# A gated graph network on one core: three more ranks turned by the transposing transfer, norm batches of four and two

## The chip, the cores and the metric

The kernel runs on 1 core of one Trainium2 chip. The metric is the time of one execution on the device in microseconds. The profile is of one execution with its own time.

## What is computed

64 graphs of 128 nodes with 128 channels go through five layers of a gated graph network and a residual layer norm:

```python
A = (adj != 0)
h = x
for l in range(5):
    m = einsum('bnd,de->bne', h, weight[l])
    agg = einsum('bij,bid->bjd', A, m)
    gi, gh = agg @ w_ih.T + b_ih, h @ w_hh.T + b_hh      # three gates each
    r, z = sigmoid(i_r + h_r), sigmoid(i_z + h_z)
    n = tanh(i_n + r * h_n)
    h = (1 - z) * n + z * h
y = x + h * mask
out = (y - mean(y)) / sqrt(var(y) + 1e-5)
```

## The kernel before

Four graphs make a tile of 128 channels by 512 columns, so there are 16 tiles and 80 steps (tile, layer). The steps stand in a fixed order: five lanes of three tiles, and one tile that is spread over the lanes. The program of each engine is one loop over slots s = 0 to 79. The state `hT` of a tile is scaled and lies as channels by nodes. It is cast to an fp16 high and low half (`h_parts`), and a transposing transfer on SyncE's queue (`to_nodes`, L322) lays these out as nodes by channels (`h_nodes`) for the aggregation.

In slot s the engines do, in this order:

- TensorE: `P_r` from the state (three matmuls), `P_hn` (three; waits for `t` of slot s - 1), `P_r` from the aggregate (three; waits for `g_lo`), the aggregate of step s + 1, `P_z` from the state (waits for the z sigmoid of step s - 1), `P_in` (waits for the state of step s - 2), `P_z` from the aggregate.
- ScalarE: z sigmoid of step s - 1 (L528), tanh of step s - 1 (L542), the cast of the state of step s + 3 (L558), r sigmoid of step s (L537), `g_hi` of step s + 1 (L549), then what is listed for the slot: `split_up`, `unscale`.
- VectorE: `minus_change` of step s - 1 (L674), statistics (0, 1) if listed, first part of a chain entry, `reset_hidden` (`t_sb`, L689), `aggregate_low` (`g_lo`, L700), second part of a chain entry, `candidate` (L695), `new_state` of step s - 1 (h, L681), then `split_down`, `join_down`, statistics (2, 3), third part of a chain entry.
- GpSimd: `keep_part` of step s - 1 (`e_sb`, z times state, L1003), `state_low` of step s + 3 (`h_parts`, L1011), then `join_up`, `residual` (L1040) and `normalize` (L1046) as listed.

A finished tile has a rank, 0 to 15, in the order in which the tiles finish. Ranks 0 to 4 finish at steps 20 to 24, ranks 5 to 10 at steps 49 to 54, ranks 11 to 15 at steps 75 to 79. The state of a finished tile must be turned to nodes by channels, unscaled, added to `nodes` (the input x), and normalized. Two ways of turning are in use:

- By transfer (ranks below `BY_TRANSFER`): ScalarE and VectorE copy the upper and lower 16-bit halves of the words to `split` (`split_up`, `split_down`), a transposing transfer on SyncE's queue turns them into `halves`, GpSimd and VectorE put them together in `plain` two slots later (`join_up`, `join_down`). Both copies wait for the last state of their tile.
- By TensorE (`turn`, L408): four fp32 transposes into a PSUM bank, which `unscale` reads.

The layer norm takes `bn_stats` of a rank (L780), then for a batch of ranks (`NORM_BATCHES`) a chain of 12 small VectorE stages on all columns of the batch, each waiting for the stage before, which gives `rstd` and `shift`. `CHAIN` lists which stages stand in the three parts of a slot: `slot: (batch, part 1, part 2, part 3)`. Stage 0 is three instructions. `normalize` is one GpSimd instruction for each graph, and `NORMALIZE` lists how many a slot holds. The last two batches are normalized behind the loop.

Of the kernel before, what the change touches and what calls it, by code (L numbers as in the profile page):

```python
# [31 lines left out]
def gated_graph_layers(  # L32
# [51 lines left out]
    def done(step):  # L84

        return step + 1
# [20 lines left out]

    SPLIT_UP = {24: 0, 27: 1, 30: 2, 33: 3, 36: 4, 51: 5, 54: 6, 57: 7}  # L110
    BY_TRANSFER = 8
    TURN = {62: 8, 64: 9, 66: 10}
    TURN_EARLY = {77: 11, 78: 12, 79: 13}
    UNSCALE = {63: (8, (0, 1, 2, 3)), 65: (9, (0, 1, 2, 3)), 67: (10, (0, 1, 2, 3))}
    for _slot, _rank in SPLIT_UP.items():
        UNSCALE[_slot + 4] = (_rank, (0, 1))
        UNSCALE[_slot + 5] = (_rank, (2, 3))
    UNSCALE_LATE = {77: 11, 78: 12, 79: 13}
    RESIDUAL = {30: 0, 33: 1, 36: 2, 39: 3, 42: 4, 57: 5, 60: 6, 63: 7, 64: 8, 66: 9, 68: 10, 78: 11, 79: 12, 80: 13}
    STATS = {31: 0, 34: 1, 37: 2, 40: 3, 43: 4, 58: 5, 61: 6, 64: 7, 65: 8, 67: 9, 69: 10}  # L120


    NORM_BATCHES = [(0, 5), (5, 8), (8, 11), (11, 14), (14, 16)]
    NORM_BATCH_OF = [b for b, (r0, r1) in enumerate(NORM_BATCHES) for _ in range(r0, r1)]
    CHAIN = {44: (0, (), (0, 1), ()), 45: (0, (), (2, 3), ()), 46: (0, (), (4, 5), ()), 47: (0, (), (6, 7), ()),
# [4 lines left out]
    CHAIN_STAGES = 12  # L130

    ROOTED = len(NORM_BATCHES) - 2
    ROOTED_STAGES = 8
    NORMALIZE = {}
    _counts = {50: 3, 51: 3, 52: 3, 53: 1, 54: 3, 55: 1, 56: 3, 57: 1, 58: 2,
               71: 3, 72: 3, 73: 3, 74: 3, 75: 3, 76: 3, 77: 3, 78: 2, 79: 1}
    _next = 0
    for _slot, _count in _counts.items():
        NORMALIZE[_slot] = range(_next, _next + _count)
# [16 lines left out]
    with ctx:  # L156
# [107 lines left out]
        def graph(ap, b):  # L264
            return ap[:, b * N:(b + 1) * N]
# [28 lines left out]
        def turn_bank(rank):  # L294

            return {12: P_agg[0], 14: P_agg[1], 15: P_agg[0]}.get(rank, P_T)
# [4 lines left out]
        def _(sp):  # L301
# [48 lines left out]
            for s in range(END + 1):  # L350
                if s - 1 in SPLIT_UP:
                    turn_halves(SPLIT_UP[s - 1])
                if s < 3:
# [21 lines left out]
        def _(pe):  # L375
# [22 lines left out]
            def turn(rank):  # L398
                t = RANKED[rank]
                pe.wait_ge(s_h, done(FINAL[t]))  # L400
                if rank == BY_TRANSFER:
                    pe.wait_ge(s_peaks, len(BATCHES))
                elif rank in (12, 14):
                    pe.wait_ge(s_glo, done(STEPS - 2 if rank == 12 else STEPS - 1))
                else:
                    pe.wait_ge(s_unscaled, {13: 12, 15: 13}.get(rank, rank))
                for b in range(PER_TILE):
                    mm = nc.tensor.transpose(graph(turn_bank(rank), b), graph(hT[t], b), ident[:, :])  # L408
                mm.then_inc(s_T, 1)
# [12 lines left out]
            def slot(s):  # L422
                b, l = buf(s), LAYER[s]
                h = hi(h_parts[b]), lo(h_parts[b])
                g = g_hi[s % 2][:, :], g_lo[s % 2][:, :]
                def r_state():
                    pe.wait_ge(s_hlo, done(s))
                    if s >= 1:
                        pe.wait_ge(s_rsig, done(s - 1))
                    three_pass(P_r, gate(whh_hi, GR), gate(whh_lo, GR), *h, True, False)  # L430

                def n_state():
                    if s >= 1:
                        pe.wait_ge(s_t, done(s - 1))
                    three_pass(P_hn, gate(whh_hi, GN), gate(whh_lo, GN), *h, True, True).then_inc(s_hn, 1)

                def z_state():
                    if s >= 1:
                        pe.wait_ge(s_zsig, done(s - 1))
                    three_pass(P_z, gate(whh_hi, GZ), gate(whh_lo, GZ), *h, True, False)  # L440

                def r_aggregate():
                    if TILE[s] == 0:
                        pe.wait_ge(s_ulo, l + 1)
                    pe.wait_ge(s_glo, done(s))
                    three_pass(P_r, gate(u_hi[l], GR), gate(u_lo[l], GR), *g, False, True).then_inc(s_r, 1)

                def n_aggregate():
                    if s == 1:
                        pe.wait_ge(s_peaks, 4)  # L450
                    if s >= 2:
                        pe.wait_ge(s_h, done(s - 2))
                    three_pass(P_in[s % 2], gate(u_hi[l], GN), gate(u_lo[l], GN), *g, True, True).then_inc(s_in, 1)

                def z_aggregate():
                    three_pass(P_z, gate(u_hi[l], GZ), gate(u_lo[l], GZ), *g, False, True).then_inc(s_z, 1)

                r_state()
                if s < RAMP:
                    if s == 1:  # L460
                        spread(P_in[1], 3)
                        pe.wait_ge(s_peaks, 3)
                    if s >= 1:
                        aggregate(s)
                    n_state()
                    z_state()
                    r_aggregate()
                    if s == RAMP - 1:
                        aggregate(s + 1)
                    n_aggregate()  # L470
                    z_aggregate()
                else:
                    n_state()
                    r_aggregate()
                    if s + 1 < STEPS:
                        aggregate(s + 1)
                    if s in TURN_EARLY:
                        turn(TURN_EARLY[s])
                    z_state()
                    n_aggregate()  # L480
                    z_aggregate()
                if s in FOLD:
                    pe.wait_ge(s_ulo, FOLD[s])
                    fold(P_T, FOLD[s])
                if s in SPREAD:
                    if SPREAD[s] == 4:
                        pe.wait_ge(s_ulo, LAYERS)
                    else:
                        pe.wait_ge(s_peaks, SPREAD[s])
                    spread(P_T, SPREAD[s])  # L490
                if s in TURN:
                    turn(TURN[s])

            pe.wait_ge(s_eye_bf, 1)
            spread(P_hn, 0)
# [26 lines left out]
        def _(act):  # L522
# [60 lines left out]
            def unscale(rank, graphs):  # L583
                t = RANKED[rank]
                if rank < BY_TRANSFER:
                    act.wait_ge(s_join_up, rank + 1)
                    act.wait_ge(s_join_down, rank + 1)
                    turned = plain[rank % 2]
                else:
                    act.wait_ge(s_T, rank - BY_TRANSFER + 1)  # L590
                    turned = turn_bank(rank)
# [8 lines left out]
            def root(batch):  # L600

                r0, r1 = NORM_BATCHES[batch]
                c = slice(r0 * PER_TILE, r1 * PER_TILE)
# [17 lines left out]
            for s in range(STEPS):  # L621
# [16 lines left out]
                if s in START:  # L638
                    scaled_start(START[s])
                if s in SPLIT_UP:  # L640
                    split_up(SPLIT_UP[s])
                if s in UNSCALE:
                    unscale(*UNSCALE[s])
                if s in UNSCALE_LATE:
# [5 lines left out]
            nc.scalar.activation(tables[:, :], warm[:, :], ACT.Sqrt)  # L650
            root(len(NORM_BATCHES) - 2)
            for rank in range(TAIL_RANK, TILES):
                if rank == NORM_BATCHES[-1][0]:
                    root(len(NORM_BATCHES) - 1)
                act.wait_ge(s_rstd, NORM_BATCH_OF[rank] + 1)
# [14 lines left out]
        def _(dve):  # L670
# [93 lines left out]
            def finish(rank, graphs):  # L764
                t = RANKED[rank]
                dve.wait_ge(s_nodes[t], 16)
                dve.wait_ge(s_T, rank - BY_TRANSFER + 1)
                for b in graphs:
# [155 lines left out]
            for s in range(END):  # L924
# [12 lines left out]
                if s in PEAKS:  # L937
                    peaks_of(P_T, PEAKS[s])
                if s in STATS:
                    row_stats(STATS[s], (0, 1))  # L940
                if s in CHAIN:
# [15 lines left out]
                if s >= 1:  # L957
                    new_state(s - 1)
                if s in SPLIT_UP:
                    split_down(SPLIT_UP[s])  # L960
# [4 lines left out]
                if s in LARGEST:  # L965
                    largest(LARGEST[s])
                if s in STATS:
                    row_stats(STATS[s], (2, 3))
                if s in CHAIN:
# [26 lines left out]
        def _(pool):  # L996
# [64 lines left out]
            for s in range(END + 1):  # L1061
# [13 lines left out]
                if s - 2 in SPLIT_UP:  # L1075
                    join_up(SPLIT_UP[s - 2])
                if s in RESIDUAL:
                    residual(RESIDUAL[s])
                for col in NORMALIZE.get(s, ()):
# [36 lines left out]
```

## Time and profile before

| | |
|---|---|
| median of 3 runs | 384.07 us (383.62 to 654.67) |
| profiled execution | 384.5 us, its span 382.7 us |
| TensorE busy | 359.8 us, 94% of the span |
| VectorE, ScalarE, GpSimd busy | 335.1, 295.3, 255.5 us |
| granted clock of TensorE, mean | 0.984 |

Busy times are sums over the span. The span runs from the first to the last instruction.

### The profile page before, as it was taken

To read this page: it belongs to the slowest core of one execution; us is meant where nothing else is said; L and a number is where in the kernel's file an instruction comes from. 1 tells how busy PE (TensorE), PEld (TensorE's weight loads), DVE (VectorE), ACT (ScalarE), POOL (GpSimd) and SP (SyncE) were. 2 spreads that over 40 slices of the span, in tenths; PEclk is the share of its full clock that TensorE was granted. 3 is DMA by queue.
4 is the path that set the end of the run, shared out by engine and by line. 5 is a ranking of instruction groups with operands and counts; after the bars stand their busy time and mean duration, and the time that the engine had idled before them with its cause. 6 is when DMAs were issued, how large, how long until landed. Compare 5 with 4: busy or idle time off the path is not lost.

```text
span 382.7 us, 6888 instructions
## 1 busy us (share of the span) xinstructions
PE 359.8 (94%) x2147; PEld 184.2 (48%) x2147; DVE 335.1 (88%) x653; ACT 295.3 (77%) x502; POOL 255.5 (67%) x276
## 2 busy tenths in 40 slices
PE   1999999999999999999999999999999999999950
PEld 0544555555555555555555555555555555544530
DVE  6989888889889899999988878999997899998885
ACT  3677777777888788889888886878878887777773
POOL 1895555555565567678657585888876666688673
PEclk9999999999999999999999999999999999999985
DMA  8668655445555756776533222475534332244314
GB/s 237 146 110 180 123 118 119 95 110 111 118 131 130 142 119 138 150 152 137 112 66 74 55 56 57 84 137 110 111 83 76 63 57 57 55 84 111 82 29 137
DMA packets 126644, 40.79 MB, mean 107 GB/s; under 512 B 93072, under 2 KB 126480, under 8 KB 126608
## 3 DMA queue, kind: packets, MB, share of 16 engines
q1 hardware_dynamic: 126080, 40.09, 50.4%
q8 instruction: 17, 0.28, 0.3%
q10 hardware_dynamic: 528, 0.26, 0.2%
q14 instruction: 19, 0.16, 0.1%
HBM read 13.34 MB, written 4.19 MB: 46 GB/s over the span
## 4 chain that ended last, share of the span: by engine, by line
PE 87%; DVE 8%; ACT 2%; issue 1%; DMA 1%; DVEq 0%; SPq 0%; ACTq 0%
PE P_r L377 9%; PE P_r L379 9%; PE P_r L378 9%; PE P_z L379 9%; PE P_z L378 9%; PE P_z L377 9%; PE P_agg L394 4%; PE P_agg L392 4%; PE P_hn L377 4%; PE P_in L378 4%; PE P_in L377 4%; PE P_in L379 4%; PE P_hn L379 4%; PE P_hn L378 4%; DMA w_sb<-in_w_T 1%
## 5 line engine op out<-in xcount | busy, mean ns | idle before, releaser
L1003 POOL TENSOR_TENSOR e_sb<-z_sb,hT 128x512 f32<-128x512 f32 x80 | 101.9, 1273 | 95.6 <-ACT z_sb L528 95.4
L1011 POOL TENSOR_TENSOR h_parts<-hT,h_parts 128x512 f16<-128x512 f32 x79 | 93.3, 1181 | 21.1 <-ACT h_parts L558 19.9
L528 ACT ACTIVATE z_sb<-P_z,bias_rz,scale 128x512 f32<-128x512 f32 x80 | 62.2, 778 | 50.7 <-PE P_z L379 50.5
L689 DVE SCALAR_TENSOR_TENSOR t_sb<-P_hn,scale,r_sb 128x512 f32<-128x512 f32 x80 | 59.8, 748 | 29.9 <-ACT r_sb L537 29.5
L542 ACT ACTIVATE P_in<-P_in,columns_sb,scale 128x512 f32<-128x512 f32 x80 | 59.9, 748 | 12.7 <-DVE P_in L695 12.1
L537 ACT ACTIVATE r_sb<-P_r,bias_rz,scale 128x512 f32<-128x512 f32 x80 | 62.3, 779 | 6.7 <-PE P_r L379 4.8
L674 DVE SCALAR_TENSOR_TENSOR P_in<-z_sb,P_in 128x512 f32<-128x512 f32 x80 | 55.3, 691 | 8.9 <-ACT P_in L542 8.3
L681 DVE SCALAR_TENSOR_TENSOR hT<-P_in,scale,e_sb 128x512 f32<-128x512 f32 x80 | 59.3, 741 | 0.1
L695 DVE TENSOR_TENSOR P_in<-P_in,t_sb 128x512 f32<-128x512 f32 x80 | 55.2, 690 | 0.4
L700 DVE TENSOR_TENSOR g_lo<-P_agg,g_hi 128x512 f16<-128x512 f32 x80 | 54.4, 680 | 0.0
L549 ACT CAST g_hi<-P_agg 128x512 f16<-128x512 f32 x80 | 46.3, 579 | 1.7 <-PE P_agg L394 1.7
L558 ACT CAST h_parts<-hT 128x512 f16<-128x512 f32 x76 | 46.3, 609 | 0.0
L392 PE MATMUL P_agg<-A,h_nodes 128*128 128x128 f16 x320 | 44.3, 219 | 0.3 <-DVE h_nodes L715 0.2
L394 PE MATMUL P_agg<-A,h_nodes 128*128 128x128 f16 x320 | 44.3, 219 | 0.0
L392 PEld LDWEIGHTS P_agg<-A,h_nodes 128*128 128x128 f16 x320 | 31.3, 98 | 9.9 <-DVE h_nodes L715 0.5
L394 PEld LDWEIGHTS P_agg<-A,h_nodes 128*128 128x128 f16 x320 | 31.3, 98 | 9.2
L377 PE MATMUL P_r<-g_hi,u_hi 128*128 128x512 f16 x80 | 30.4, 380 | 1.0 <-DVE g_lo L700 1.0
L377 PE MATMUL P_hn<-h_parts,whh_hi 128*128 128x512 f16 x80 | 30.4, 379 | 0.0
L377 PE MATMUL P_r<-h_parts,whh_hi 128*128 128x512 f16 x80 | 30.3, 379 | 0.0
L378 PE MATMUL P_r<-h_parts,whh_hi 128*128 128x512 f16 x80 | 30.3, 379 | 0.0
L379 PE MATMUL P_r<-h_parts,whh_lo 128*128 128x512 f16 x80 | 30.3, 379 | 0.0
L378 PE MATMUL P_hn<-h_parts,whh_hi 128*128 128x512 f16 x80 | 30.3, 379 | 0.0
(138 smaller groups left out, 730.2 us busy)
## 6 DMA issues: line engine op xcount, KB each, us to landing
adj_sb<-in_adj SPq DMA_DIRECT2D x16, 256.0 KB, 3.5
nodes<-in_x SPq DMA_DIRECT2D x16, 256.0 KB, 3.1
out_h<-nodes SPq DMA_DIRECT2D x15, 256.0 KB, 2.5
hT<-in_xT SPq DMA_DIRECT2D x12, 256.0 KB, 3.3
h_nodes<-h_parts SPq DMA_TRANSPOSE x79, 3.1
raw<-in_xT SPq DMA_DIRECT2D x4, 256.0 KB, 5.4
w_sb<-in_w_T SPq DMA_DIRECT2D x1, 384.0 KB, 4.3
wT_sb<-in_weightT SPq DMA_DIRECT2D x1, 320.0 KB, 4.9
```

Of the source, the lines that this page charges most:

```text
L377: nc.tensor.matmul(bank[:, :], w_hi, m_hi, start=first, stop=False)
L378: nc.tensor.matmul(bank[:, :], w_hi, m_lo, start=False, stop=False)
L379: return nc.tensor.matmul(bank[:, :], w_lo, m_hi, start=False, stop=last)
L392: nc.tensor.matmul(graph(P_agg[step % 2], q), graph(hi(h_nodes[b]), q), graph(A[t], q), start=True, stop=False)
L394: mm = nc.tensor.matmul(graph(P_agg[step % 2], q), graph(lo(h_nodes[b]), q), graph(A[t], q), start=False, stop=True)
L528: nc.scalar.activation(z_sb[step % 2][:, :], P_z[:, :], ACT.Sigmoid, bias=column(bias_rz, 1), scale=scale_col(step, OUT)).then_inc(s_zsig, 1)
L537: nc.scalar.activation(r_sb[step % 2][:, :], P_r[:, :], ACT.Sigmoid, bias=column(bias_rz, 0), scale=scale_col(step, OUT)).then_inc(s_rsig, 1)
L542: nc.scalar.activation(P_in[step % 2][:, :], P_in[step % 2][:, :], ACT.Tanh, bias=column(columns_sb, BIH + GN), scale=scale_col(step, OUT) ...
L681: nc.vector.scalar_tensor_tensor(out=hT[TILE[step]][:, :], in0=P_in[step % 2][:, :], scalar=scale_col(step, NEG), in1=e_sb[step % 2][:, :] ...
L689: nc.vector.scalar_tensor_tensor(out=t_sb[step % 2][:, :], in0=P_hn[:, :], scalar=scale_col(step, BHN), in1=r_sb[step % 2][:, :], op0=ALU. ...
L1003: nc.gpsimd.tensor_tensor(e_sb[step % 2][:, :], z_sb[step % 2][:, :], hT[TILE[step]][:, :], ALU.mult).then_inc(s_e, 1)
L1011: nc.gpsimd.tensor_tensor(lo(h_parts[buf(step)]), hT[TILE[step]][:, :], hi(h_parts[buf(step)]), ALU.subtract).then_inc(s_hlo, 1)
```

## The change

Ranks 8 to 10 are turned by the transfer as well. `TURN` is gone, with its call at the end of TensorE's slot. The splits of ranks 5 to 10 stand every three slots from slot 50 on (ranks 5 to 7 stood at 51, 54 and 57). Residual and statistics follow a split by six and seven slots. The batches of ranks 5 to 10 are (5, 9) and (9, 11) instead of (5, 8) and (8, 11). The chain of the first stands in slots 67 to 72 instead of 65 to 70, that of the second in 73 to 76 instead of 71 to 74. GpSimd normalizes four columns a slot from slot 73 to 77 and two in slots 78 and 79, instead of three a slot from 71 to 77, two in 78 and one in 79.

```diff
-    SPLIT_UP = {24: 0, 27: 1, 30: 2, 33: 3, 36: 4, 51: 5, 54: 6, 57: 7}
-    BY_TRANSFER = 8
-    TURN = {62: 8, 64: 9, 66: 10}
+    SPLIT_UP = {24: 0, 27: 1, 30: 2, 33: 3, 36: 4, 50: 5, 53: 6, 56: 7, 59: 8, 62: 9, 65: 10}
+    BY_TRANSFER = 11
-    UNSCALE = {63: (8, (0, 1, 2, 3)), 65: (9, (0, 1, 2, 3)), 67: (10, (0, 1, 2, 3))}
+    UNSCALE = {}
-    RESIDUAL = {30: 0, 33: 1, 36: 2, 39: 3, 42: 4, 57: 5, 60: 6, 63: 7, 64: 8, 66: 9, 68: 10, 78: 11, 79: 12, 80: 13}
-    STATS = {31: 0, 34: 1, 37: 2, 40: 3, 43: 4, 58: 5, 61: 6, 64: 7, 65: 8, 67: 9, 69: 10}
-    NORM_BATCHES = [(0, 5), (5, 8), (8, 11), (11, 14), (14, 16)]
+    RESIDUAL = {_slot + 6: _rank for _slot, _rank in SPLIT_UP.items()} | {78: 11, 79: 12, 80: 13}
+    STATS = {_slot + 7: _rank for _slot, _rank in SPLIT_UP.items()}
+    NORM_BATCHES = [(0, 5), (5, 9), (9, 11), (11, 14), (14, 16)]
-             65: (1, (), (0, 1), ()), 66: (1, (), (2, 3), ()), 67: (1, (), (4, 5), ()), 68: (1, (), (6, 7), ()),
-             69: (1, (), (8, 9), ()), 70: (1, (), (10, 11), ()),
-             71: (2, (0,), (1,), (2,)), 72: (2, (3,), (4,), (5,)), 73: (2, (6,), (7,), (8,)), 74: (2, (9,), (10,), (11,))}
+             67: (1, (), (0, 1), ()), 68: (1, (), (2, 3), ()), 69: (1, (), (4, 5), ()), 70: (1, (), (6, 7), ()),
+             71: (1, (), (8, 9), ()), 72: (1, (), (10, 11), ()),
+             73: (2, (0,), (1,), (2,)), 74: (2, (3,), (4,), (5,)), 75: (2, (6,), (7,), (8,)), 76: (2, (9,), (10,), (11,))}
-    _counts = {50: 3, 51: 3, 52: 3, 53: 1, 54: 3, 55: 1, 56: 3, 57: 1, 58: 2,
-               71: 3, 72: 3, 73: 3, 74: 3, 75: 3, 76: 3, 77: 3, 78: 2, 79: 1}
+    _counts = {50: 3, 51: 4, 52: 1, 53: 3, 54: 4, 55: 1, 56: 1, 57: 3, 73: 4, 74: 4, 75: 4, 76: 4, 77: 4, 78: 2, 79: 2}
...
-                if s in TURN:
-                    turn(TURN[s])
```

## Rows read from the trace of the kernel before

**Rows 1.** The page, part 1: busy time, share and instructions.

```profile
PE 359.8 (94%) x2147; PEld 184.2 (48%) x2147; DVE 335.1 (88%) x653; ACT 295.3 (77%) x502; POOL 255.5 (67%) x276
```

**Rows 2.** The waits: who for whom, us in total, times, longest.

```profile
PEld P_hn L377 <- DVE t_sb L689: 1.5, 4, 0.5
```

**Rows 3.** Windows of slots 50, 58, 62, 68, 74: length, busy times, clock, DMA.

```profile
234.64:238.97 4.33, 4.33 (x28) 2.21 (x27) 3.53 (x8) 3.22 (x5) 2.80 (x3) 1.00 0.32 61
269.29:273.62 4.33, 4.33 (x27) 2.20 (x26) 4.33 (x9) 3.75 (x7) 4.23 (x6) 1.00 0.65 140
286.62:291.38 4.76, 4.76 (x31) 2.68 (x30) 4.12 (x9) 3.85 (x8) 2.39 (x2) 1.00 0.30 56
313.92:318.25 4.33, 4.33 (x28) 2.21 (x27) 3.83 (x10) 3.34 (x6) 3.20 (x3) 1.00 0.32 61
339.94:344.46 4.52, 4.50 (x27) 2.10 (x26) 4.43 (x9) 3.21 (x6) 3.68 (x6) 1.00 0.52 116
```

**Rows 4.** Timeline, slots 50 and 51: start, duration, engine, line, tiles.

```profile
240.03 0.74 DVE L681 SCALAR_TENSOR_TENSOR hT<-P_in,scale,e_sb 128x512 f32<-128x512 f32 x1
239.25 0.78 ACT L528 ACTIVATE z_sb<-P_z,bias_rz,scale 128x512 f32<-128x512 f32 x1 [0.72 <-PE P_z L379]
242.49 0.63 ACT L581 COPY split<-hT 128x512 uint16<-128x512 uint16 x1
241.36 0.38 PE L377 MATMUL P_z<-h_parts,whh_hi 128*128 128x512 f16 x1
```

**Rows 5.** Timeline, slot 58 (the first row) and slots 68 to 70.

```profile
272.90 0.73 DVE L689 SCALAR_TENSOR_TENSOR t_sb<-P_hn,scale,r_sb 128x512 f32<-128x512 f32 x1
...
317.01 0.75 DVE L689 SCALAR_TENSOR_TENSOR t_sb<-P_hn,scale,r_sb 128x512 f32<-128x512 f32 x1 [0.46 <-ACT r_sb L537]
318.27 0.43 DVE L821 SCALAR_TENSOR_TENSOR newton<-half 128x12 f32<-128x12 f32 x1
318.83 0.69 DVE L695 TENSOR_TENSOR P_in<-P_in,t_sb 128x512 f32<-128x512 f32 x1
319.56 0.75 ACT L542 ACTIVATE P_in<-P_in,columns_sb,scale 128x512 f32<-128x512 f32 x1 [0.25 <-DVE P_in L695]
320.24 0.61 ACT L558 CAST h_parts<-hT 128x512 f16<-128x512 f32 x1
320.74 0.78 ACT L537 ACTIVATE r_sb<-P_r,bias_rz,scale 128x512 f32<-128x512 f32 x1
321.64 0.75 DVE L689 SCALAR_TENSOR_TENSOR t_sb<-P_hn,scale,r_sb 128x512 f32<-128x512 f32 x1 [0.21 <-ACT r_sb L537]
323.19 0.69 DVE L695 TENSOR_TENSOR P_in<-P_in,t_sb 128x512 f32<-128x512 f32 x1
325.99 0.75 DVE L689 SCALAR_TENSOR_TENSOR t_sb<-P_hn,scale,r_sb 128x512 f32<-128x512 f32 x1 [0.48 <-ACT r_sb L537]
...
317.42 1.26 POOL L1040 TENSOR_TENSOR nodes<-plain,nodes 128x512 f32<-128x512 f32 x1
319.39 1.27 POOL L1003 TENSOR_TENSOR e_sb<-z_sb,hT 128x512 f32<-128x512 f32 x1 [0.71 <-ACT z_sb L528]
```

**Rows 6.** Timeline, slots 73 and 74: small VectorE operations and GpSimd.

```profile
338.89 1.16 DVE L821 SCALAR_TENSOR_TENSOR newton<-half 128x12 f32<-128x12 f32 x1
341.23 0.15 DVE L825 SCALAR_TENSOR_TENSOR rstd<-newton,rstd 128x12 f32<-128x12 f32 x1
338.86 1.16 POOL L1011 TENSOR_TENSOR h_parts<-hT,h_parts 128x512 f16<-128x512 f32 x1 [0.82 <-ACT h_parts L558]
340.00 1.32 POOL L1046 TENSOR_SCALAR nodes<-nodes,rstd,shift 128x128 f32<-128x128 f32 x3
```

**Rows 7.** Timeline behind the last slot.

```profile
371.25 0.76 DVE L796 SCALAR_TENSOR_TENSOR square_sum<-stats 128x12 f32<-128x12 f32 x1
368.33 1.27 POOL L1003 TENSOR_TENSOR e_sb<-z_sb,hT 128x512 f32<-128x512 f32 x1
370.71 1.26 POOL L1040 TENSOR_TENSOR nodes<-plain,nodes 128x512 f32<-128x512 f32 x1 [1.11 <-ACT plain L595]
```

## Prediction

> **What bounds the kernel now.** I read the page's first part, then the waits, then slot by slot. TensorE is busy for 359.8 of 382.7 us [rows 1], and after the start-up the waits show it held only four times, 1.5 us with its weight loads counted, each time by `reset_hidden` (`t_sb`) on VectorE [rows 2]. The windows, cut at the first `P_r<-h_parts` matmul of a slot, show the floor: a slot takes 4.33 us with TensorE busy throughout (slot 50), 4.76 us where a turn of a rank stands in it (slot 62), and 4.52 us where TensorE waits (slot 74) [rows 3]. So a matmul removed is time gained, and every other edit is free as long as `t` of slot s is early enough: `P_hn` of slot s+1 starts three matmuls (0.65 us) into that slot, `t` takes 0.75 us and a release some 0.06 us, so `t` may start up to 4.33 + 0.65 - 0.81 = 4.17 us after its slot's start. I call that start t(s); past 4.17, TensorE pays the excess.
>
> Second, what moves t(s). One loop does: `t`, `g_lo`, the small operations of the normalization chain, `candidate` (u), tanh, the cast of the state, the r sigmoid, next `t`. In slots 68 to 70 [rows 5] it takes 4.35 us with one pair of small operations (321.64 to 325.99, of which 1.55 to u), 4.63 us with a pair whose first is held (317.01 to 321.64, of which 1.82 to u), and so 4.07 without any: 1.26 to u, 0.73 to tanh, 0.68 to the cast, 0.50 to the sigmoid, 0.90 to `t`.
>
> Third, what holds a small operation. The one at 318.27 took 0.43 us instead of some 0.17, beside GpSimd's residual addition of 317.42, which ended at 318.68. The one at 338.89 took 1.16 us, until GpSimd's `h_parts` subtraction of 338.86 ended [rows 6]. They wait for a running GpSimd tensor_tensor; in return the one at 341.23 took 0.15 us beside normalizations.
> The Trainium skill ("SBUF — State Buffer", "Who interferes with whom") has the same lock for an operation with two SBUF inputs, but against any GpSimd instruction that reads SBUF, normalizations too; the row at 341.23 speaks against that wider reading here.
>
> **The change part by part.**
>
> *Turns removed.* Slots 62, 64 and 66 lose four transposes each, 4.76 - 4.33 = 0.43 us [rows 3]: -1.29 us, all on TensorE's path.
>
> *Split moved from slot 51 to 50.* Rank 5 ends at step 49, and h(49) is written by VectorE at 240.03 to 240.77, late in slot 50's program [rows 4]. ScalarE's `split_up` now stands ahead of the z sigmoid that began at 239.25, so ScalarE waits until 240.77, copies (0.63 us by the copy at 242.49, some 0.56 before the next starts) and begins the sigmoid at about 241.38. It ends at 242.16. TensorE's `P_z` matmul of slot 51, at 241.36 before, waits for it until 242.22: +0.86. Behind it in ScalarE's queue: tanh 0.68, cast 0.68, sigmoid 0.50, and `t` 0.90 later, at 244.14, ends at 244.89. `P_hn` of slot 52 would start at 238.97 + 4.33 + 0.86 + 0.65 = 244.81 and starts at 244.95: +0.14. Together +1.00 us. The other new splits come at least three slots after their state and wait for nothing. GpSimd and the transfers behind it have over 2 us to spare before `aggregate` needs them.
>
> *Three more ranks by transfer.* Each adds a ScalarE copy, a VectorE split and join and a GpSimd join, and unscaling moves from one slot to two. Slots 57 to 59 have the same pattern before (split 57, statistics 58, join 59): VectorE is busy for all of slot 58's 4.33 us, yet TensorE does not wait [rows 3], and t(58) = 272.90 - 269.29 = 3.61 [rows 5]. New slots 50 to 66 repeat it every three slots, and 4.07 against 4.33 brings the lag back between. Cost nothing; without that cover each split or join would cost its 1.2 us. SyncE's added transfers are issued ahead of that slot's transfer for `h_nodes`, which by my count of that slot (split done 2.6 us into it, next transfer due some 4) still lands before it is needed.
>
> *Chain of batch 1 at slots 67 to 72.* Before, the three longer slots let VectorE catch up. Now it enters with t(66) = 3.61, t(67) = 3.61 + 4.07 - 4.33 = 3.35. Slot 67 has four small operations (0.28 + 2 x 0.09 = 0.46, an estimate from rows 5): t(68) = 3.55. Slot 68 holds one behind residual 9: + 0.30 = 3.85. Slots 69 and 70: + 0.02 each, t(71) = 3.89. In slot 71 residual 10 stands on GpSimd. tanh starts 3.87 + 1.55 + 0.73 - 4.33 = 1.82 into the slot, the cast 2.50, the subtraction 3.18, the residual runs 4.32 to 5.58. The z product (`e_sb`) is ready 1.14 us after the next slot's start (319.39 - 318.25), at 5.47, so now it follows the residual without a gap, 5.58 to 6.85. The first small operation, at 3.89 + 1.26 = 5.15, is held by the residual, and the second, which needs the first's result, finds the product running and is held until 6.85: u at 6.93 instead of 5.44. The loop is 3.04 + 2.81 = 5.85 and t(72) = 5.41. Before, the product came 0.71 us after the residual [rows 5], and the second slipped between. In slot 72 the sigmoid is at 4.51, `g_hi` at 5.19, z at 5.66, the product at 6.52 to 7.79, and the first small operation at 6.67 is held again: u at 7.97.
>
> *Chain of batch 2 at 73 to 76.* u at 7.97 puts tanh at 8.70, cast at 9.38 and the subtraction at 10.06 to 11.22, which holds the first small operation as at 338.89; `t` is then 0.14 after it: t(73) = 11.36 - 4.33 = 7.03, an excess of 2.86 us that TensorE has paid. Then 0.19 a slot (4.52 - 4.33, rows 3) three times: 3.43. Before, the excess at its end was 0.43 (4.60 - 4.17, near the sum of slots 73 to 75). So +3.00 us. The fourth normalization per slot delays the product by 0.44 us, which the next `t` covers, as it waits for the subtraction until later.
>
> *Tail.* The second normalization in slot 79 moves the product from 368.33 by some 0.34 us, and h(79) with it. Behind it the statistics end by 371.55, but the small operation at 371.25 is held by the residual of 370.71 until 371.97 anyway [rows 7]. Zero; bound above 0.34.
>
> Sum: -1.29 + 1.00 + 3.00 + 0 = +2.71 us. Against the profiled execution of 384.5 us (span 382.7 and 1.8 around it) that is 387.2; the median of the runs, 384.07, is 0.4 lower: **386.8 us**. Bounds of what no row shows: the held second operation costs between 0 (it slips through, as at 318.83) and 1.27 us (a whole product, 319.39) in each of two slots; I take the upper ends because the gap of 0.71 us is gone. The wait in slot 50 costs between 0.8 and 1.3.
>
> **The rivals.**
>
> *Nothing is caught by the product.* If residual 10 ends before 5.4, or the port lets both small operations through, t(72) = 4.19 and t(73) = 4.80, excess 0.63 + 0.57 = 1.20, less 0.43: +0.77. Sum +0.48: 384.6. For it: no row of before shows a product holding them. Against: 338.89 shows the subtraction, the same kind of operation, doing it. Chance 0.15.
>
> *Caught in slot 72 alone.* Even then the second operation of slot 72 starts at 4.19 + 1.45 = 5.64, after the product at 5.47: held until 6.74, t(73) = 5.88, excess 1.71 + 0.57 - 0.43 = 1.85, sum +1.56: 385.6. Chance 0.15.
>
> *Caught earlier, from slot 70.* The second operation of slot 70 starts at 5.32, only 0.15 us ahead of the product. From a t(70) above 4.02 it is held; slots 71 and 72 follow as above, t(73) about 8.45 and the excess 4.85: sum about +4.1, 388.2. Chance 0.10.
>
> *The gain is kept* (the other side). If t(71) stays under 3.6, the chain of batch 2 starts as before: -1.29 + 1.00 = -0.29, 383.8. For it: before, t(69) was 321.64 - 318.25 = 3.39. Against: that was after three longer slots. Chance 0.06.
>
> *Normalizations hold small operations too.* As a mechanism of this kernel: 16 normalizations in slots 73 to 76, 0.44 us each, each slot's small operation held for up to one: 4 x 0.44 = 1.8 on top of the forecast, 388.6. The row at 341.23 speaks against it. It is what the Trainium skill's rule in that section would make of these slots. Chance 0.03.
>
> *The transfers queue up on SyncE.* From the point where `h_nodes` lands more than 3 us late, each of six splits could hold TensorE for over a microsecond; only such a thing can be over 2% (7.7 us). Against it: TensorE waits in none of the slots before with such a transfer. Chance 0.03.
>
> **How the numbers follow.** The forecast itself has 0.47, from 386.1 to 387.6. The range 384.3 to 388.4 takes in the first three rivals and leaves out the rest and the edges. 2% is about what a measurement of this kernel can tell from no change; every case but the last lies within it, and 0.01 is left for a gain that I don't see: faster 0.01, same 0.96, slower 0.03.
>
> **What would show it.** Slots 62, 64, 66 at 4.33 us: the gain. Slot 51 at about 5.2 and 52 at 4.5, with ScalarE idle before `split_up` and released by `hT`: the split's move. Slots 53 to 66 at 4.33 throughout: the transfers are covered. Small operations of over 1 us in slots 71 and 72, and slots 72 to 74 together some 2.5 to 3 us over 13: the catch. Small operations of 0.17 us there and a t(73) near 4.8 would make the prediction wrong, as would a ScalarE that doesn't wait in slot 50.

## The result and the profile after

| | before | changed |
|---|---|---|
| median | 383.88 us (4 runs) | 386.99 us (4 runs, 386.65 to 387.45) |
| profiled execution, its span | 384.5, 382.7 us | 386.98, 385.2 us |

The ratio is 1.0077, with a 95% interval of 1.0065 to 1.0089: by the medians the changed kernel is 3.1 us slower, against 2.7 forecast. One run of before lay far off, at 654.67 us: the median above counts it, the ratio leaves it out. The change is under 2%, so "the same" by that bound, but clear of the noise.

The page's first part, which answers to [rows 1]: TensorE's busy time is no smaller though 12 transposes are gone, since the records of slots that wait are longer (4.66 us busy in slot 72 below, for the same 4.33 us of work), and VectorE is busy 6 us more.

```profile
PE 360.0 (93%) x2135; PEld 182.1 (47%) x2135; DVE 341.1 (89%) x659; ACT 296.8 (77%) x505; POOL 257.5 (67%) x279
```

The longest waits that bear on the change, in the changed kernel (who for whom, us in total, times, longest; `...` marks lines left out). The first row answers to [rows 2], 1.5 us there. The second is `P_in` held for a new state, which did not appear before; the third is ScalarE's wait ahead of `split_up`.

```profile
PEld P_hn L375 <- DVE t_sb L685: 4.1, 8, 1.0
...
PEld P_in L375 <- DVE hT L677: 2.4, 2, 1.4
...
ACT split L577 <- DVE hT L677: 2.3, 1, 2.3
```

The windows of slots 51, 52, 62 and 72 to 77, cut as in [rows 3] (length, busy times, clock, DMA):

```profile
238.60:243.72 5.12, 4.50 (x28) 2.15 (x27) 2.96 (x6) 3.31 (x6) 2.83 (x5) 1.00 0.55 102
243.72:248.17 4.45, 4.45 (x28) 2.10 (x27) 3.69 (x6) 3.50 (x6) 4.45 (x7) 1.00 0.32 59
287.15:291.49 4.34, 4.34 (x28) 2.21 (x27) 4.34 (x7) 3.63 (x6) 3.33 (x4) 1.00 0.32 60
330.50:336.03 5.53, 4.66 (x27) 1.94 (x26) 5.12 (x10) 3.10 (x6) 3.49 (x4) 1.00 0.25 47
336.03:341.38 5.35, 4.78 (x28) 1.95 (x28) 5.32 (x10) 3.13 (x6) 2.43 (x3) 1.00 0.43 52
341.38:346.39 5.01, 4.50 (x28) 2.09 (x27) 5.01 (x11) 3.45 (x6) 4.50 (x7) 1.00 0.28 52
346.39:350.90 4.51, 4.51 (x28) 2.10 (x26) 4.51 (x9) 3.22 (x6) 4.11 (x7) 1.00 0.52 116
350.90:355.41 4.51, 4.50 (x27) 2.10 (x26) 4.51 (x9) 3.21 (x6) 4.10 (x7) 1.00 0.51 116
355.41:360.60 5.19, 5.17 (x32) 2.57 (x31) 5.19 (x11) 3.75 (x9) 4.77 (x10) 1.00 0.64 151
```

Slot by slot, from slot 41 on, the two traces differ in nothing but this:

| slots | before | changed | difference |
|---|---|---|---|
| 62, 64, 66 (turns) | 3 x 4.76 | 4.34, 4.33, 4.33 | -1.28 |
| 51, 52 | 4.33, 4.33 | 5.12, 4.45 | +0.91 |
| 71 to 77 | 31.18 | 34.46 | +3.28 |

From the start of slot 41 to that of slot 79 it is 167.22 us before and 170.09 after, +2.87 (the rest is rounding). Behind that start both take 19.8 us to the end of the span. From the start of slot 5 to that of slot 41, which no edit touches, every kernel here takes 158.5 us. Ahead of slot 5 there is a scatter that has nothing to do with the edits: in the profiled executions of this study slot 5 starts between 36.3 and 37.6 us. So I compare slot lengths as well as medians; the slot lengths repeat to 0.03 us from one kernel to the next.

**The wait in slot 50.** This is the timeline of ScalarE, as in [rows 4]. It is idle for 2.28 us before the copy, released by the state of step 49, and starts the z sigmoid at 240.94. Last, TensorE's first `P_z` matmul of slot 51, released by that sigmoid.

```profile
237.56 0.58 ACT L545 CAST g_hi<-P_agg 128x512 f16<-128x512 f32 x1
240.41 0.62 ACT L577 COPY split<-hT 128x512 uint16<-128x512 uint16 x1 [2.28 <-DVE hT L677]
240.94 0.77 ACT L524 ACTIVATE z_sb<-P_z,bias_rz,scale 128x512 f32<-128x512 f32 x1
...
241.76 0.39 PE L375 MATMUL P_z<-h_parts,whh_hi 128*128 128x512 f16 x1 [0.61 <-ACT z_sb L524]
```

**The catch in slots 71 and 72.** The timeline of VectorE, and below it GpSimd's, answers to [rows 5]:

```profile
330.35 0.75 DVE L685 SCALAR_TENSOR_TENSOR t_sb<-P_hn,scale,r_sb 128x512 f32<-128x512 f32 x1 [0.60 <-ACT r_sb L533]
...
331.62 0.44 DVE L809 TENSOR_TENSOR newton<-rstd 128x16 f32<-128x16 f32 x1
332.09 1.19 DVE L812 SCALAR_TENSOR_TENSOR half<-newton,row_sum 128x16 f32<-128x16 f32 x1
333.20 0.69 DVE L691 TENSOR_TENSOR P_in<-P_in,t_sb 128x512 f32<-128x512 f32 x1
...
336.00 0.75 DVE L685 SCALAR_TENSOR_TENSOR t_sb<-P_hn,scale,r_sb 128x512 f32<-128x512 f32 x1 [0.21 <-ACT r_sb L533]
...
337.26 1.15 DVE L821 SCALAR_TENSOR_TENSOR rstd<-half,rstd 128x16 f32<-128x16 f32 x1
338.45 0.17 DVE L825 SCALAR_TENSOR_TENSOR shift<-mean_sum,rstd 128x16 f32<-128x16 f32 x1
338.54 0.69 DVE L691 TENSOR_TENSOR P_in<-P_in,t_sb 128x512 f32<-128x512 f32 x1
...
330.75 1.26 POOL L1036 TENSOR_TENSOR nodes<-plain,nodes 128x512 f32<-128x512 f32 x1
331.99 1.26 POOL L999 TENSOR_TENSOR e_sb<-z_sb,hT 128x512 f32<-128x512 f32 x1
...
337.12 1.27 POOL L999 TENSOR_TENSOR e_sb<-z_sb,hT 128x512 f32<-128x512 f32 x1 [0.68 <-ACT z_sb L524]
```

The first small operation, of 331.62, takes 0.44 us and ends at 332.06, just behind GpSimd's residual of 330.75, which ends at 332.01. The product follows at once, at 331.99, 0.10 us ahead of the second small operation, which takes 1.19 us. In slot 72 the product starts at 337.12, 0.14 us ahead of the first small operation, which takes 1.15 us; the second, at 338.45, takes 0.17. From `t` to candidate it is 2.85 us in slot 71, where it is 1.55 with a pair that nothing holds [rows 5].

### The profile page after: what moved, and what is told of

It reads as the page before. It is cut to its first block, busy times and chain, and to the rows that moved or that the text cites. A ratio compares the mean times of both kernels' runs of the same rounds, so it can differ in the third digit from the quotient of the medians.

```text
span 385.2 us, 6897 instructions
## 1 busy us (share of the span) xinstructions
PE 360.0 (93%) x2135; PEld 182.1 (47%) x2135; DVE 341.1 (89%) x659; ACT 296.8 (77%) x505; POOL 257.5 (67%) x279
## 3 DMA queue, kind: packets, MB, share of 16 engines
HBM read 13.34 MB, written 4.19 MB: 46 GB/s over the span
## 4 chain that ended last, share of the span: by engine, by line
PE 57%; DVE 19%; issue 9%; POOL 7%; ACT 6%; DMA 1%; DVEq 0%; SPq 0%; ACTq 0%; POOLq 0%
PE P_r L375 6%; PE P_r L377 5%; PE P_r L376 5%; PE P_z L375 5%; PE P_z L377 5%; PE P_z L376 5%; DVE t_sb L685 4%; DVE P_in L691 4%; ACT r_sb L533 3%; PE P_agg L390 3%; PE P_agg L392 3%; PE P_in L377 3%; PE P_in L375 3%; PE P_in L376 3%; PE P_hn L375 3%
## 5 line engine op out<-in xcount | busy, mean ns | idle before, releaser
L375 PE MATMUL P_in<-g_hi,u_hi 128*128 128x512 f16 x80 | 30.3, 379 | 1.4 <-DVE hT L677 1.4
L375 PE MATMUL P_z<-h_parts,whh_hi 128*128 128x512 f16 x80 | 30.3, 379 | 0.6 <-ACT z_sb L524 0.6
L377 PE MATMUL P_hn<-h_parts,whh_lo 128*128 128x512 f16 x80 | 30.3, 379 | 0.0
```

Of the source, the lines that this page charges most:

```text
L375: nc.tensor.matmul(bank[:, :], w_hi, m_hi, start=first, stop=False)
L377: return nc.tensor.matmul(bank[:, :], w_lo, m_hi, start=False, stop=last)
```

## The experiments

All times below are medians, beside the median of the kernel before that was measured with them: 384.42 us for the first four experiments, 384.14 for the next four, 384.15 for the last. "Slots" is the time from the start of slot 41 to that of slot 79, minus the 167.22 us of the kernel before.

| kernel | median | minus before | slots |
|---|---|---|---|
| the changed kernel (before: 383.88) | 386.99 | +3.11 | +2.87 |
| ScalarE's copy back in slot 51 | 386.43 | +2.01 | +2.00 |
| before, that copy in slot 50 | 384.85 | +0.43 | +0.94 |
| chain of batch 1 in 67, 69, 70, 72 | 385.78 | +1.36 | +1.67 |
| before, turns twice | 385.56 | +1.14 | +1.29 |
| chain of batch 1, second of each pair moved | 383.67 | -0.47 | -0.52 |
| three normalizations a slot | 388.02 | +3.88 | +3.89 |
| before, both chains moved | 383.98 | -0.16 | -0.43 |
| all three edits | 382.89 | -1.25 | -1.28 |
| and batch 2 once more | 382.28 | -1.87 | -1.73 |

### The wait in slot 50

The first kernel takes the suspected wait out of the changed kernel (its edit is shown). The second puts it alone into the kernel before, by the same edit with 50 in place of 51.

```diff
+    COPY_UP = {(51 if _rank == 5 else _slot): _rank for _slot, _rank in SPLIT_UP.items()}
-                if s in SPLIT_UP:
-                    split_up(SPLIT_UP[s])
+                if s in COPY_UP:
+                    split_up(COPY_UP[s])
```

> The changed kernel, with only ScalarE's copy of rank 5's upper halves put back to slot 51 (VectorE's split stays in 50). Theory (ScalarE waits in slot 50 for the last state of rank 5, and the z sigmoid behind it is late): slots 51 and 52 return from 5.12 and 4.45 us to 4.33 each, the time falls by 0.9 us against the changed kernel. Rival (VectorE's added split in slot 50, or the transfer, is what TensorE waits for): no change, or more, since the transfer now starts some 1.7 us later.

Slots 51 and 52 are at 4.33 us each and nothing else moves: 0.87 us less than the changed kernel by the slots, where the two slots alone give 5.12 + 4.45 - 8.66 = 0.91. The ratio to the kernel before is 1.0046 (1.0029 to 1.0064). VectorE's split in slot 50 and the later transfer cost nothing. Slots 71 to 77 are as in the changed kernel, so the loss there does not depend on the one in slots 51 and 52.

> The kernel before, with only ScalarE's copy of rank 5 moved from slot 51 to slot 50. Theory: +0.9 to +1.0 us against the kernel before, in slots 51 and 52, nothing elsewhere. Rival (the wait is absorbed where the later slots have slack): under 0.3 us.

Slots 51 and 52 are at 5.15 and 4.45 us, all others as before: +0.94 by the slots. The median moves by only 0.43 (ratio 1.0014, 1.0003 to 1.0025), half of what the slots say, though the interval reaches up to 0.96 us. Its profiled execution reached slot 5 0.8 us earlier than that of before, the scatter named above, but whether that explains the medians is not settled. The slot lengths decide for the theory; the medians alone would not.

### The price of a turn

```diff
-                for b in range(PER_TILE):
+                for b in list(range(PER_TILE)) * (2 if rank in (8, 9, 10) else 1):
```

> The kernel before, with the four transposes of ranks 8, 9 and 10 issued twice (the same values written twice). Theory (each turn is 0.43 us on TensorE's path): slots 62, 64 and 66 at 5.2 us and +1.3 us. Rival (part of a turn is hidden under waits, so that its removal gave less than 1.29): +0.6 us or less.

Slots 62, 64 and 66 take 5.20, 5.20 and 5.21 us: 0.44 us for each added set of four transposes. It is +1.29 in all slots together, since slot 73 is 0.04 us shorter, and the ratio is 1.0030 (1.0017 to 1.0044). So the removed turns were worth what the forecast gave them, and none of it was hidden.

### Where the chain of batch 1 stands

```diff
-             67: (1, (), (0, 1), ()), 68: (1, (), (2, 3), ()), 69: (1, (), (4, 5), ()), 70: (1, (), (6, 7), ()),
-             71: (1, (), (8, 9), ()), 72: (1, (), (10, 11), ()),
+             67: (1, (), (0, 1, 2), ()), 69: (1, (), (3, 4, 5), ()),
+             70: (1, (), (6, 7, 8), ()), 72: (1, (), (9, 10, 11), ()),
```

> The changed kernel with the same 12 chain stages of batch 1 in slots 67, 69, 70 and 72, three each, so that none stands in slots 68 and 71 beside a residual. Theory (a small operation is held by the residual, then by the product that follows it, and the lag then puts the next ones beside the product): no small operation of over 0.5 us in slots 67 to 72, t(73) near 4.4 and an excess of about 0.8 us at the end of slot 77 instead of 3.7, so about 2.9 us less than the changed kernel. Rival (VectorE simply has too much work in slots 65 to 76, the same in this kernel): within 0.5 us of the changed kernel.

By the slots it is 1.2 us less than the changed kernel, not 2.9, so the expectation missed. The timeline of its slot 72, VectorE above GpSimd, shows by how little:

```profile
334.46 0.75 DVE L685 SCALAR_TENSOR_TENSOR t_sb<-P_hn,scale,r_sb 128x512 f32<-128x512 f32 x1 [0.20 <-ACT r_sb L533]
...
335.72 0.17 DVE L812 SCALAR_TENSOR_TENSOR half<-newton,row_sum 128x16 f32<-128x16 f32 x1
335.93 0.17 DVE L821 SCALAR_TENSOR_TENSOR rstd<-half,rstd 128x16 f32<-128x16 f32 x1
336.13 1.20 DVE L825 SCALAR_TENSOR_TENSOR shift<-mean_sum,rstd 128x16 f32<-128x16 f32 x1
337.26 0.69 DVE L691 TENSOR_TENSOR P_in<-P_in,t_sb 128x512 f32<-128x512 f32 x1
...
336.04 1.26 POOL L999 TENSOR_TENSOR e_sb<-z_sb,hT 128x512 f32<-128x512 f32 x1 [1.13 <-ACT z_sb L524]
```

Slot 71 is now at 4.34 us and slot 72 at 4.47. But t(72) is 4.03 us, and the third small operation of slot 72 comes 0.09 us behind the start of the product and is held for 1.20 us; slots 73 and 74 take 5.19 and 5.01. The rival falls all the same: the same work cost 1.2 us less. What I had left out is that three operations ahead of candidate are a longer row: t(70) and t(71) are 4.07 and 4.31, and even with no small operation in slot 71, t(72) is still late enough for the third one to meet the product. In slot 70 the third one, at 327.50, got through 0.04 us ahead of the product of 327.54.

So the next kernel takes the second operation of each slot off that loop, and leaves the slots as they were:

```diff
-             67: (1, (), (0, 1), ()), 68: (1, (), (2, 3), ()), 69: (1, (), (4, 5), ()), 70: (1, (), (6, 7), ()),
-             71: (1, (), (8, 9), ()), 72: (1, (), (10, 11), ()),
+             67: (1, (), (0,), (1,)), 68: (1, (), (2,), (3,)), 69: (1, (), (4,), (5,)),
+             70: (1, (), (6,), (7,)), 71: (1, (), (8,), (9,)), 72: (1, (), (10,), (11,)),
```

> The changed kernel with the 12 chain stages of batch 1 still two a slot in slots 67 to 72, but the second of each pair moved from ahead of candidate to the end of the slot, behind the new state. The same work in the same slots. Theory (what costs is where a small operation meets GpSimd's product, on the loop through candidate and tanh): t(72) near 3.7 instead of 5.50, t(73) near 4.0 as before the change, and the excess of slots 71 to 77 is 0.4 to 0.5 us instead of 3.7, so 3.2 us less than the changed kernel. Held operations at the end of a slot may show up to 1.2 us and cost nothing. Rival (VectorE has too much work there): within 0.5 us of the changed kernel.

Slots 71 to 76 are at 4.33 us, slot 77 at 5.09. By the slots it is 3.39 us less than the changed kernel, a little more than expected, and the ratio to the kernel before is 0.9984 (0.9974 to 0.9995). VectorE does the same work in the same slots, and it is still busy for nearly all of them; these are the windows of slots 71, 72 and 77:

```profile
326.91:331.24 4.33, 4.33 (x27) 2.21 (x26) 4.29 (x8) 3.17 (x5) 3.19 (x3) 1.00 0.32 61
331.24:335.57 4.33, 4.33 (x27) 2.21 (x26) 4.33 (x10) 3.21 (x5) 2.86 (x3) 1.00 0.34 64
352.90:357.99 5.09, 5.08 (x31) 2.57 (x30) 5.09 (x11) 3.74 (x8) 4.66 (x9) 1.00 0.65 155
```

This is its VectorE timeline in slot 71. The operation ahead of candidate is still held by the residual, for 0.43 us, and the one behind the new state for 0.80, but the next `t` starts at 334.60, 3.36 us into its slot.

```profile
331.27 0.43 DVE L808 TENSOR_TENSOR newton<-rstd 128x16 f32<-128x16 f32 x1
331.62 0.68 DVE L690 TENSOR_TENSOR P_in<-P_in,t_sb 128x512 f32<-128x512 f32 x1
...
332.88 0.80 DVE L811 SCALAR_TENSOR_TENSOR half<-newton,row_sum 128x16 f32<-128x16 f32 x1
333.61 0.68 DVE L669 SCALAR_TENSOR_TENSOR P_in<-z_sb,P_in 128x512 f32<-128x512 f32 x1
...
334.60 0.73 DVE L684 SCALAR_TENSOR_TENSOR t_sb<-P_hn,scale,r_sb 128x512 f32<-128x512 f32 x1
```

An operation that is held costs only what stands behind it on the loop. This decides against the rival of too much work on VectorE: the whole 3.28 us by which slots 71 to 77 had grown went with six stages moved within their slots.

### The normalizations

```diff
-    _counts = {... 73: 4, 74: 4, 75: 4, 76: 4, 77: 4, 78: 2, 79: 2}
+    _counts = {... 73: 3, 74: 3, 75: 3, 76: 3, 77: 7, 78: 3, 79: 2}
```

> The changed kernel with three normalizations in each of slots 73 to 76, seven in 77 and three in 78 instead of four, four and two. Theory (the fourth one only moves the product, behind what the next t waits for): slots 73 to 76 unchanged to 0.05 us each. Rival (GpSimd's load, or normalizations that hold VectorE's small operations, makes part of the 3.7 us): 0.4 us or more less in slots 74 to 77.

Neither the theory nor the rival came true. By the slots it is 1.0 us slower than the changed kernel (ratio to before 1.0105, 1.0091 to 1.0119): slots 72 and 73 are the same, slot 74 takes 5.71 us instead of 5.01 and slot 75 takes 4.84 instead of 4.51. The timelines show slots 73 and 74, first of this kernel, VectorE above GpSimd:

```profile
342.66 1.18 DVE L799 TENSOR_TENSOR gap_square<-mean_gap 128x8 f32<-128x8 f32 x1
343.76 0.69 DVE L691 TENSOR_TENSOR P_in<-P_in,t_sb 128x512 f32<-128x512 f32 x1
...
341.27 1.31 POOL L1042 TENSOR_SCALAR nodes<-nodes,rstd,shift 128x128 f32<-128x128 f32 x3
342.55 1.26 POOL L999 TENSOR_TENSOR e_sb<-z_sb,hT 128x512 f32<-128x512 f32 x1
```

And the changed kernel:

```profile
343.16 0.15 DVE L799 TENSOR_TENSOR gap_square<-mean_gap 128x8 f32<-128x8 f32 x1
343.23 0.68 DVE L691 TENSOR_TENSOR P_in<-P_in,t_sb 128x512 f32<-128x512 f32 x1
...
341.77 1.79 POOL L1042 TENSOR_SCALAR nodes<-nodes,rstd,shift 128x128 f32<-128x128 f32 x4
343.53 1.27 POOL L999 TENSOR_TENSOR e_sb<-z_sb,hT 128x512 f32<-128x512 f32 x1
```

With four normalizations GpSimd's product starts at 343.53, behind the small operation of 343.16. With three it starts at 342.55, 0.11 us ahead of it, and holds it for 1.18 us. The fourth normalization was not free cover: it kept the product away, and was worth 1.0 us. The operation at 343.16 took 0.15 us with the fourth normalization still running until 343.56, so that one did not hold it; the kernel with everything together, below, shows normalizations that do hold.

### The chains moved in the kernel before, and everything together

The chain of batch 1 is split as above, in its own slots 65 to 70, and that of batch 2 no longer has a stage ahead of `t`:

```diff
+             71: (2, (), (0, 1), (2,)), 72: (2, (), (3, 4), (5,)), 73: (2, (), (6, 7), (8,)), 74: (2, (), (9, 10), (11,))
```

> The kernel before with both chains placed anew: batch 1 one stage ahead of candidate and one at the end of each slot, batch 2 two and one, none ahead of t. Theory: the 0.43 us of slots 73 to 75 go, nothing else changes. Rival (operations at the end of a slot delay the next minus_change and with it t): no gain, or a loss of some 0.5 us.

All slots from 67 to 76 are at 4.33 us and the 0.43 us are gone from the slots. The medians don't show it: the ratio is 1.0001 (0.9991 to 1.0011), and the interval reaches down to 0.35 us less only. As in slot 50, it is the slot lengths that speak for the theory.

> The changed kernel with ScalarE's copy of rank 5 in slot 51 and both chains placed as in the kernel before with moved chains. Theory: all slots from 50 to 76 at 4.33 us, so the 1.29 us of the turns and the 0.43 us of slots 73 to 75 are gained and nothing is given back: 1.7 us less than the kernel before, 4.6 less than the changed kernel. Rival (the three longer slots are needed for VectorE to catch up, wherever the chain stands): it stays above the kernel before.

The ratio to the kernel before is 0.9970 (0.9959 to 0.9982): 0.3% faster, clear of the noise and under the 2% bound. Slots 50 to 76 are at 4.33 us, so the rival, that VectorE needs the three longer slots, falls. Slot 77 is 0.46 us over its 4.77. TensorE is idle there for 0.23 us before the four transposes of rank 11, released by the state that VectorE finished at 353.95:

```profile
354.00 0.66 PE L406 MATMUL P_T<-ident,hT 128*128 128x128 f32 x4 [0.23 <-DVE hT L677]
...
353.21 0.74 DVE L677 SCALAR_TENSOR_TENSOR hT<-P_in,scale,e_sb 128x512 f32<-128x512 f32 x1
```

This kernel also shows normalizations that hold small operations, here in slot 73:

```profile
338.47 0.34 DVE L795 TENSOR_TENSOR mean_gap<-stats 128x8 f32<-128x8 f32 x1
338.85 0.39 DVE L799 TENSOR_TENSOR gap_square<-mean_gap 128x8 f32<-128x8 f32 x1
...
337.46 1.76 POOL L1042 TENSOR_SCALAR nodes<-nodes,rstd,shift 128x128 f32<-128x128 f32 x4
```

Nothing else runs on GpSimd until 339.36. At 0.44 us each (an estimate, a quarter of the 1.76) the third normalization ends at 338.78 and the fourth at 339.22; the two operations end at 338.81 and 339.24, after 0.34 and 0.39 us where 0.15 to 0.18 is usual. So a normalization can hold a small operation too, here for less than its own 0.44 us, and TensorE does not pay for it: slot 73 is at 4.33 us.

The last kernel moves one more stage a slot behind the state:

```diff
-             73: (2, (), (0, 1), (2,)), 74: (2, (), (3, 4), (5,)), 75: (2, (), (6, 7), (8,)), 76: (2, (), (9, 10), (11,))
+             73: (2, (), (0,), (1, 2)), 74: (2, (), (3,), (4, 5)), 75: (2, (), (6,), (7, 8)), 76: (2, (), (9,), (10, 11))
```

> The kernel with all three edits, with one more stage of each of batch 2's slots moved behind the new state (one ahead of candidate, two behind). There the transposes of rank 11 in slot 77 started 0.42 us late, released by the state of step 75. Theory (three stages a slot put the lag of slot 76 at 4.04 us, and the state of step 75 behind it is late): t(76) near 3.5, slot 77 at 4.8 us instead of 5.23, 0.45 us less than the kernel with all three edits, 2.1 less than the kernel before. Rival (the operations behind the state are held by the product and delay minus_change until t is late all the same): slots 74 to 77 no shorter.

Slot 77 is at 4.77 us, and every slot from 50 on stands at its floor (4.33 us, or 4.77 with the transposes of a late rank). t(76) is 3.92, not 3.5: operations behind the state that are held do delay `minus_change`, as the rival had it, and in slot 75 even `t`, at 4.12. But it stays under 4.17. The median is 382.28 us, ratio to the kernel before 0.9962 (0.9947 to 0.9977), 1.87 us less, where the slots say 1.73 and the two terms 1.29 + 0.43 = 1.72.

## Why the prediction came out right, step by step

The forecast was 386.8 us, and 386.99 was measured. It took 2% as about what a measurement of this kernel can tell from no change; the interval of the ratio is 0.24% wide, so a change of 0.8% was plain. By its own steps:

- **Turns removed**, -1.29: measured -1.28, and +1.29 for doubling them. Right.
- **Wait in slot 50**, +0.86 and +0.14: measured +0.79 and +0.12, and +0.94 together when made alone. Right in kind and nearly in size; VectorE finished the state of step 49 at 240.37, 1.77 us into slot 51, where before it was 1.80.
- **Three more ranks by transfer cost nothing**: slots 53 to 66 are at 4.33 us in the changed kernel and in every variant of it, with t(66) = 3.61 as taken from slot 58. Right.
- **The catch in slots 71 and 72**: the residual, then the product without a gap, then the second small operation. Forecast: t(72) = 5.41, measured 5.50. Forecast in slot 72: the product ahead of the first small operation; measured so, by 0.14 us. Right, and the split chain of batch 1 shows that without it the whole loss of slots 71 to 77 is gone.
- **The size of slots 71 to 77**, +3.00: measured +3.28. Most of the difference is in slot 77, whose four transposes of rank 11 wait for the state of step 75; the forecast did not follow that path. `P_hn` starts 0.83 us into slot 77 instead of 0.65, which is the last of the forecast's three steps of 0.19. The transposes start another 0.23 us late, at 358.16, right behind the state that ends at 358.10:

```profile
357.37 0.73 DVE L677 SCALAR_TENSOR_TENSOR hT<-P_in,scale,e_sb 128x512 f32<-128x512 f32 x1
358.16 0.66 PE L406 MATMUL P_T<-ident,hT 128*128 128x128 f32 x4
```

  The other 0.05 us is the chain. The path of the excess was not quite as put either: part of it comes as `P_in` waiting for the state of step s - 2 (2.4 us of waits), not only as `P_hn` waiting for `t`.
- **The lag that enters slot 71**: this step missed, and luck covered it. The forecast had t(70) = 3.87 and t(71) = 3.89; measured are 4.19 and 4.21, mostly since VectorE stands idle for 0.26 us before candidate in slot 69. The forecast's own rule for the rival "caught earlier" was that from a t(70) above 4.02 the second operation of slot 70 is held, which would have given about 388.2. It was not held: it ran at 327.46 in 0.17 us, because the product came only at 327.70, 1.56 us after the start of slot 71 and not 1.14. ScalarE had an `unscale` ahead of the z sigmoid there, which the forecast did not count:

```profile
326.25 0.71 ACT L591 ACTIVATE plain<-plain,scale 128x128 f32<-128x128 f32 x2
326.85 0.78 ACT L524 ACTIVATE z_sb<-P_z,bias_rz,scale 128x512 f32<-128x512 f32 x1
...
327.70 1.27 POOL L999 TENSOR_TENSOR e_sb<-z_sb,hT 128x512 f32<-128x512 f32 x1 [1.26 <-ACT z_sb L524]
```

  In slot 71 the 0.32 us of extra lag hardly counts, as the second operation is held until the product ends in either case.
- **The fourth normalization, covered**: this step missed. Its time is covered, but its place matters. By moving the product it saved 1.0 us, which the experiment with three showed. The forecast compared only the end of the product with the next `t`, not its start with the small operation.
- **The tail**, 0: behind the start of slot 79 both take 19.8 us. The product starts 5.70 us behind it instead of 5.46, so it moved by 0.24 us where the forecast had 0.34, and nothing came of it. Right.

The rival "nothing is caught" had 0.15 and would have given 384.6; the 1.19 us in slot 71 and 1.15 us in slot 72 are against it. The rival "normalizations hold small operations too" would have given 388.6, and its 1.8 us are not there: the small operation ahead of candidate takes 0.15 us in each of slots 73 to 76. But the row at 341.23 on which the forecast turned it down does not speak against the mechanism. Its last normalization ends at 341.32, so only 0.09 us of it was left, and a hold that short would not show in an operation of 0.15 us. The Trainium skill ("SBUF — State Buffer", "Who interferes with whom") has a GpSimd instruction that reads SBUF hold an operation with two SBUF inputs. For the product, the residual and the subtraction this case's traces agree (1.19, 0.44 and 1.16 us). For normalizations they agree in part: 0.34 and 0.39 us in the kernel with all three edits, but 0.15 us at 343.16 in the changed one.

What stays open is the idle 0.26 us in slot 69. It is there in the changed kernel, with the copy back in slot 51, with the chain off the residuals and with three normalizations a slot, and not in the kernel before or where one operation of batch 1 a slot stands ahead of candidate; the profile names nothing that VectorE waits for. I did not test it. Nor did I try the forecast's catch one slot earlier or later by itself. And no kernel here keeps the three turns with the changed chain slots, so how much of the lag comes from the missing longer slots, and how much from the two slots that the chain moved or from the added splits and joins, is not shown.

## What to carry to other kernels

When one engine's loop has little slack, a cheap operation is not priced by its own 0.17 us but by what it meets: put it where nothing on the loop stands behind it, not where there is idle time on average. Before moving a wait or a copy one slot earlier, look at whether its input is already there, since all that is queued behind it moves too. And when a change makes longer slots shorter, check what used the slack: here the change as a whole lost more in slots 71 to 77 (3.28 us) than the three turns had cost (1.28 us), as the chains stood. And when two operations miss each other by a tenth of a microsecond, work out the start of both, with all that is queued ahead of each.

## What the runs showed of the hardware

- A small VectorE operation on SBUF of 0.15 to 0.18 us took up to 1.20 us when it started 0.09 to 0.14 us behind a GpSimd tensor_tensor of 1.27 us (the products of 331.99 and 337.12 in the changed kernel, 336.04 and 342.55 in two others), and ended with it. Started 0.25 us ahead of the product (322.76 in the changed kernel, against 323.01), it took 0.17, with the idle 0.26 us that stay open behind it.
- Two small operations that depend on each other did not both slip between two adjacent GpSimd tensor_tensors: the first got in at the end of the residual (332.01), and the second met the product that had begun at 331.99.
- Four GpSimd tensor_scalars of 0.44 us back to back held two such operations for 0.34 and 0.39 us, each to the end of one tensor_scalar (338.47 and 338.85 in the kernel with all three edits). Others, as that at 343.16 in the changed kernel, passed in 0.15 us with more than that left of the tensor_scalar. What decides between the two is not shown.
- Less work on GpSimd made the kernel 1.0 us slower, by bringing its next instruction forward.
